# Fetching the scales of a weight chunk in one or two transfers, with new order tables

**Profiler page.** One profiled execution on the slowest core, in us unless ns is written; L12 is line 12 of the kernel. 1 busy time (PEld: TensorE's weight loads), 2 busy tenths in 40 slices (PEclk: granted clock), 3 DMA queues, 4 the chain that ended last, 5 costly groups with the idle time before them and its releaser, 6 DMA issues. The chain is left out here.

```text
span 534.0 us, 5774 instructions
## 1 busy us (share of the span) xinstructions
PE 474.5 (89%) x1556; PEld 281.9 (53%) x1556; DVE 426.6 (80%) x635; ACT 363.7 (68%) x634; POOL 307.8 (58%) x293
## 2 busy tenths in 40 slices
PE   8358987779999989989999997999999589999994
PEld 5112444445456554554565554556665256788882
DVE  4687999898898999988999999879898695444442
ACT  4984694256899976858878967759976352555551
POOL 3146656455788556846866876748463564444540
PEclk9778998869999999999999997999999999999999
DMA  4367564421545444223543531313332410100001
GB/s 151 103 221 227 176 214 123 129 69 53 176 129 152 126 120 129 94 62 118 167 130 120 181 108 51 106 61 96 125 98 80 135 57 1 39 1 1 2 0 39
DMA packets 34564, 55.73 MB, mean 104 GB/s; under 512 B 5562, under 2 KB 11626, under 8 KB 34532
## 3 DMA queue, kind: packets, MB, share of 16 engines
q1 hardware_dynamic: 34532, 55.36, 33.8%
HBM read 54.00 MB, written 1.35 MB: 104 GB/s over the span
## 5 line engine op out<-in xcount | busy, mean ns | idle before, releaser
L914 POOL TENSOR_TENSOR hC<-hs,rows_bc 128x512 f32<-128x512 f32 x128 | 167.0, 1311 | 91.8 <-DVE hs L1042 52.8
L611 PE MATMUL U<-xT,wr 128*128 128x512 f32 (+1 forms) x696 | 189.4, 421 | 4.7 <-DVE act_t L1141 2.3
L611 PEld LDWEIGHTS U<-xT,wr 128*128 128x128 f32 (+1 forms) x696 | 131.0, 190 | 52.9 <-issue 16.7
L548 PE MATMUL Y<-hC,id_sb 128*128 128x512 f32 x256 | 133.4, 632 | 26.9 <-POOL hC L914 26.4
L1042 DVE TENSOR_TENSOR_SCAN hs<-dA,BU 128x512 f32<-128x512 f32 x112 | 136.1, 1215 | 7.1 <-ACT dA L771 1.4
L771 ACT ACTIVATE dA<-delta,nA 128x255 f32<-128x255 f32 x256 | 111.4, 498 | 41.7 <-DVE hs L1042 41.1
L677 ACT ACT_TABLE_LOAD x83 | 106.5, 1283 | 2.2 <-PEq L1248 0.7
L548 PEld LDWEIGHTS Y<-hC,id_sb 128*128 128x128 f32 x256 | 47.6, 197 | 83.7 <-POOL hC L914 51.3
L1033 DVE TENSOR_TENSOR BU<-DU,rows_bc 128x512 f32<-128x512 f32 x112 | 77.9, 696 | 8.3 <-DMA rows_bc<-rows 1.3
L646 PE MATMUL DN<-act_t,w_sb 128*128 128x512 f32 (+1 forms) x168 | 81.1, 607 | 1.5 <-issue 1.2
L922 POOL TENSOR_TENSOR wr<-w_sb,wr 128x512 fp32r<-128x512 f32 (+2 forms) x50 | 53.1, 1062 | 10.9 <-ACT wr L839 10.0
(11 more groups left out here) (133 smaller groups left out, 470.4 us busy)
## 6 DMA issues: line engine op xcount, KB each, us to landing
rows_bc<-rows SPq DMA_DIRECT2D x128, 256.0 KB, 3.5
cbs<-rows SPq DMA_DIRECT2D x10, 256.0 KB, 3.4
...
sp_q<-in_ctxT SPq DMA_DIRECT2D x4, 256.0 KB, 4.0
...
pk<-in_pkG SPq DMA_DIRECT2D x4, 256.0 KB, 4.1
```

Source lines behind the costliest of these rows:

```text
L548: nc.tensor.matmul(Y[:, :], id_sb[:, :], hC[:, u % RC, :, :], start=False, stop=(n == DS - 1)).then_inc(y_done, 1)
L611: mm = nc.tensor.matmul(bank[0:rows, :], wr[:, fi % RW, w, 2 * which + hk, 0:rows], xT[:, k % 2, v, hk, :], start=(hk == 0 and n == 0), st ...
L914: nc.gpsimd.tensor_tensor(hC[:, u % RC, :, :], hs[:, u % RH, :, :], rows_c, ALU.mult).then_inc(hc_ready, 1)
```

**Timings so far.**

| what | value |
|---|---|
| time, median of 3 runs | 534.94 us (534.24 to 535.85) |
| the profiled execution, its own time | 535.83 us |
| span of its profile | 534.0 us |
| PE (TensorE matmul) busy | 474.5 us, 89% |
| DVE (VectorE) busy | 426.6 us, 80% |
| ACT (ScalarE) busy | 363.7 us, 68% |
| POOL (GpSimd) busy | 307.8 us, 58% |

**Computes.**

```python
def step(state, xs):                       # recurrence, both layers
    d_t, B_t, C_t, u_t = xs
    dA = jnp.exp(d_t[..., None] * A)
    state = state * dA + (d_t * u_t)[..., None] * B_t[:, None, :]
    y_t = jnp.einsum('ben,bn->be', state, C_t)
    return (state, y_t)
...
def dequant_nvfp4(W_packed, scales, block=BLOCK_SIZE):
    low = W_packed & 15
    high = W_packed >> 4 & 15
    idx = jnp.stack([low, high], axis=-1).reshape(N, -1)
    vals = NVFP4_LUT[idx]
    K = vals.shape[1]
    vals = vals.reshape(N, K // block, block) * scales[:, :, None]
    return vals.reshape(N, K)
Wg = dequant_nvfp4(gate_W_packed, gate_scales)   # 2048 x 256
Wu = dequant_nvfp4(up_W_packed, up_scales)       # 2048 x 256
Wd = dequant_nvfp4(down_W_packed, down_scales)   # 256 x 2048
gate = jnp.einsum('th,nh->tn', xt, Wg)
up = jnp.einsum('th,nh->tn', xt, Wu)
gelu = jnp.tanh(0.7978845608028654 * (gate + 0.044715 * gate ** 3)) * gate * 0.5 + gate * 0.5
out = jnp.einsum('tn,hn->th', gelu * up, Wd)
...
x = x + jnp.tanh(g_xattn[0]) * _L0_xattn_ref(ctx_1024, _layernorm(x), ...)
x = x + jnp.tanh(g_ffn[0]) * _L0_ffn_ref(_layernorm(x), ...)
x = x + jnp.tanh(g_xattn[1]) * _L1_xattn_ref(ctx_1024, _layernorm(x), ...)
x = x + jnp.tanh(g_ffn[1]) * _L1_ffn_ref(_layernorm(x), ...)
```

**Patch.** The scales of a chunk go to 128 partitions, each of 8 rows to 16 of them. Before, eight transfers did it, one for each row. After, a gate or up chunk has one transfer and a down chunk two, whose source repeats each row 16 times by a step of zero. VectorE waits for the new count. The order tables of TensorE, ScalarE, GpSimd and VectorE are made anew, with the same steps in another order; the table of SyncE stays as it is.

```diff
-                for g in range(P // 16):
-                    part = slice(16 * g, 16 * g + 16)
-                    if m < 2:
-                        sp.dma_start(qs[part, :], s_in[g:g + 1, :].broadcast_to([16, QC])).then_inc(ld_q, 16)
-                    else:
-                        s_in = scale[16 * cc:16 * cc + 16, :].rearrange("(t g) h -> g t h", t=2)
-                        sp.dma_start(qs[part, :].rearrange("p (t h) -> p t h", t=2),
-                                     s_in[g:g + 1, :, :].broadcast_to([16, 2, H])).then_inc(ld_q, 16)
+                if m < 2:
+                    sp.dma_start(qs[:, :], s_in.unsqueeze(1).broadcast_to([P // 16, 16, QC])).then_inc(ld_q, 16)
+                else:
+                    for t in range(2):
+                        s_in = scale[16 * cc + t * 8:16 * cc + t * 8 + 8, :]
+                        sp.dma_start(qs[:, t * H:(t + 1) * H], s_in.unsqueeze(1).broadcast_to([P // 16, 16, H])).then_inc(ld_q, 16)
...
-                dve.wait_ge(ld_q, (1 + P // 16) * 16 * (n + 1))
+                dve.wait_ge(ld_q, 16 * sum(2 if d < GU else 3 for d in deq_order[:n + 1]))
```

```diff
-        deq.7 unit.120-121 input.122 deq.11 scan.122 mul.3.11 unit.123 input.124 mul.3.12 scan.124 unit.125 input.126
-        mul.3.13 scan.126 unit.127 chain.3.1.gate mul.3.14 chain.3.1.x mul.3.15 chain.3.1.lo mul.4.0 post.3.1
+        unit.117 input.118 mul.3.10 scan.118 unit.119 deq.7 mul.3.11 unit.120-121 input.122 deq.11 mul.3.12 scan.122
+        unit.123 mul.3.13 unit.124-125 mul.3.14 unit.126-127 mul.3.15 chain.3.1.gate chain.3.1.x post.3.1 chain.3.1.lo
...
-        chain.3.1.T down.3.13 up.3.15 down.3.14 chain.3.1.nT down.3.15 up.4.0 post.3.1 up.4.1 down.4.0 up.4.2 down.4.1
...
-        down.4.8 up.4.10 down.4.9 up.4.11 down.4.10 up.4.12 down.4.11 up.4.13 down.4.12 up.4.14 down.4.13 up.4.15
+        sum.125-127 down.3.14 chain.3.1.T down.3.15 post.3.1 chain.3.1.nT up.4.0 up.4.1 up.4.2 down.4.0 up.4.3
...
+        up.4.10 down.4.8 up.4.11 down.4.9 up.4.12 down.4.10 up.4.13 down.4.11 up.4.14 down.4.12 up.4.15 down.4.13
         down.4.14 down.4.15 post.4.1
```

More of the change, by code:

```diff
@@ L121 @@
     "tensor": """
[L122 to L136, removed]
@@ L137 @@
-        sum.103-106 up.3.5 sum.107-108 down.3.4 up.3.6 down.3.5 up.3.7 down.3.6 sum.109-111 down.3.7 up.3.8
-        chain.3.0.T sum.112 up.3.9 sum.113-114 up.3.10 sum.115 chain.3.0.nT down.3.8 down.3.9 sum.116 down.3.10
-        sum.117-119 up.3.11 sum.120-121 up.3.12 sum.122 down.3.11 up.3.13 sum.123-125 up.3.14 sum.126-127 down.3.12
-        chain.3.1.T down.3.13 up.3.15 down.3.14 chain.3.1.nT down.3.15 up.4.0 post.3.1 up.4.1 down.4.0 up.4.2 down.4.1
-        up.4.3 down.4.2 up.4.4 down.4.3 up.4.5 down.4.4 up.4.6 down.4.5 up.4.7 down.4.6 up.4.8 down.4.7 up.4.9
@@ L142 @@
-        down.4.8 up.4.10 down.4.9 up.4.11 down.4.10 up.4.12 down.4.11 up.4.13 down.4.12 up.4.14 down.4.13 up.4.15
+        prep.0.in0 prep.0.in1 fold.0 fold.1 fold.2 fold.3 fold.4 prep.0.x prep.0.dt0 prep.0.dt1 sum.0-10 prep.1.in0
+        prep.1.in1 sum.11 prep.1.x keep.13-14 prep.1.dt0 sum.12 keep.15 sum.13 keep.16 sum.14-15 prep.1.dt1 keep.17
+        chain.0.0.T sum.16 keep.18 sum.17 keep.19 chain.0.0.nT keep.20 sum.18-19 keep.21-22 sum.20-21 chain.0.0.logits
+        keep.23-24 sum.22-23 keep.25-26 sum.24-25 keep.27-28 sum.26-27 keep.29-30 sum.28-29 keep.31-32 sum.30-31
@@ new lines @@
+        keep.33 chain.0.1.T sum.32 keep.34 sum.33 chain.0.1.nT sum.34 chain.0.1.logits up.1.0 sum.35 route.1.1 sum.36
+        up.1.1 prep.2.in0 sum.37-39 prep.2.in1 sum.40-42 down.1.0 prep.2.x up.1.2 sum.43-45 down.1.1 sum.46-47 up.1.3
+        chain.1.0.T sum.48 prep.2.dt0 sum.49 up.1.4 prep.2.dt1 down.1.2 down.1.3 up.1.5 chain.1.0.nT sum.50-54
+        down.1.4 chain.1.0.logits sum.55 up.1.6 down.1.5 sum.56-57 up.1.7 down.1.6 sum.58 up.1.8 sum.59-60 down.1.7
+        up.1.9 sum.61 down.1.8 up.1.10 down.1.9 sum.62 up.1.11 sum.63 down.1.10 chain.1.1.T sum.64-65 up.1.12
@@ new lines @@
+        chain.1.1.nT down.1.11 sum.66 chain.1.1.logits up.2.0 sum.67-69 down.1.12 route.2.1 up.2.1 post.1.1 sum.70-71
+        prep.3.in0 sum.72 prep.3.in1 up.2.2 sum.73-76 prep.3.x down.2.0 up.2.3 sum.77-78 down.2.1 down.2.2 sum.79
+        up.2.4 chain.2.0.T down.2.3 prep.3.dt0 sum.80 prep.3.dt1 up.2.5 chain.2.0.nT sum.81-82 down.2.4 sum.83 up.2.6
+        sum.84 down.2.5 sum.85-87 up.2.7 sum.88 down.2.6 sum.89-90 up.2.8 sum.91 down.2.7 up.2.9 sum.92 down.2.8
+        sum.93-95 up.2.10 down.2.9 up.2.11 down.2.10 up.2.12 chain.2.1.T sum.96 down.2.11 sum.97-99 chain.2.1.nT
@@ new lines @@
+        sum.100 down.2.12 up.3.0 post.2.1 sum.101-103 up.3.1 down.3.0 up.3.2 down.3.1 up.3.3 down.3.2 sum.104 up.3.4
+        down.3.3 sum.105-107 up.3.5 down.3.4 up.3.6 sum.108 down.3.5 sum.109-111 up.3.7 chain.3.0.T down.3.6 up.3.8
+        sum.112 up.3.9 chain.3.0.nT down.3.7 sum.113-115 down.3.8 up.3.10 sum.116 down.3.9 up.3.11 down.3.10
+        sum.117-119 down.3.11 up.3.12 sum.120-121 up.3.13 down.3.12 sum.122 up.3.14 sum.123-124 down.3.13 up.3.15
+        sum.125-127 down.3.14 chain.3.1.T down.3.15 post.3.1 chain.3.1.nT up.4.0 up.4.1 up.4.2 down.4.0 up.4.3
@@ L143 @@
+        down.4.1 up.4.4 down.4.2 up.4.5 down.4.3 up.4.6 down.4.4 up.4.7 down.4.5 up.4.8 down.4.6 up.4.9 down.4.7
+        up.4.10 down.4.8 up.4.11 down.4.9 up.4.12 down.4.10 up.4.13 down.4.11 up.4.14 down.4.12 up.4.15 down.4.13
         down.4.14 down.4.15 post.4.1
@@ L145 @@
     "scalar": """
[L146 to L170, removed]
+        prep.0.in0 prep.0.in1 fold.0 fold.1 fold.2 prep.0.c11 prep.0.u0 prep.0.x fold.3 fold.4 prep.0.dt0 prep.0.dt1
@@ new lines @@
+        prep.0.ln z.0.2 decay.0-6 z.0.3 decay.7-8 prep.0.s1a decay.9-16 prep.1.u0 prep.1.u1 split.0 split.1 prep.1.x
+        decay.17-20 prep.1.dt0 decay.21 prep.1.dt1 prep.1.ln chain.0.0.norm decay.22-26 chain.0.0.hi chain.0.0.exp
+        decay.27-38 chain.0.1.norm decay.39 chain.0.1.hi z.1.2 decay.40 chain.0.1.exp decay.41 tanh.1.0 split.2 z.1.3
+        route.1.1 decay.42 split.3 decay.43-44 prep.2.u0 decay.45-47 prep.2.u1 tanh.1.1 decay.48-49 prep.2.x decay.50
+        split.4 decay.51 tanh.1.2 decay.52-53 tanh.1.3 split.5 decay.54 prep.2.dt0 chain.1.0.norm decay.55 tanh.1.4
@@ new lines @@
+        split.6 prep.2.dt1 decay.56-58 prep.2.ln split.7 chain.1.0.hi decay.59-60 tanh.1.5 chain.1.0.exp split.8
+        decay.61 tanh.1.6 decay.62-63 tanh.1.7 split.9 decay.64 tanh.1.8 split.10 decay.65-66 split.11 tanh.1.9
+        tanh.1.10 split.12 decay.67-68 split.13 decay.69 tanh.1.11 decay.70 chain.1.1.norm decay.71 split.14
+        chain.1.1.hi decay.72 tanh.1.12 decay.73 chain.1.1.exp decay.74 tanh.2.0 split.15 post.1.0 route.2.1 decay.75
+        split.16 decay.76-78 prep.3.u0 tanh.2.1 z.2.2 z.2.3 prep.3.u1 decay.79 split.17 decay.80-82 tanh.2.2 prep.3.x
@@ new lines @@
+        decay.83-84 tanh.2.3 split.18 decay.85-86 split.19 tanh.2.4 prep.3.dt0 chain.2.0.norm prep.3.dt1 tanh.2.5
+        decay.87 split.20 decay.88 chain.2.0.hi prep.3.ln split.21 decay.89-91 tanh.2.6 decay.92-94 split.22 tanh.2.7
+        decay.95-96 tanh.2.8 split.23 decay.97-98 split.24 decay.99 tanh.2.9 decay.100-101 tanh.2.10 split.25
+        decay.102-103 tanh.2.11 split.26 split.27 decay.104 tanh.2.12 chain.2.1.norm decay.105 chain.2.1.hi
+        decay.106-107 post.2.0 decay.108 split.28 tanh.3.0 tanh.3.1 split.29 decay.109 tanh.3.2 split.30 z.3.2 z.3.3
@@ new lines @@
+        tanh.3.3 split.31 decay.110-112 tanh.3.4 split.32 decay.113 tanh.3.5 split.33 decay.114-116 tanh.3.6 split.34
+        tanh.3.7 split.35 decay.117 tanh.3.8 chain.3.0.norm split.36 decay.118-119 split.37 decay.120 chain.3.0.hi
+        tanh.3.9 decay.121 tanh.3.10 decay.122-124 tanh.3.11 split.38 split.39 decay.125 tanh.3.12 split.40 decay.126
+        tanh.3.13 split.41 decay.127 tanh.3.14 split.42 tanh.3.15 split.43 post.3.0 chain.3.1.norm chain.3.1.hi
+        tanh.4.0 split.44 dsplit.4.0 tanh.4.1 split.45 tanh.4.2 split.46 dsplit.4.1 tanh.4.3 split.47 dsplit.4.2
@@ L171 @@
+        tanh.4.4 split.48 dsplit.4.3 tanh.4.5 split.49 dsplit.4.4 tanh.4.6 split.50 dsplit.4.5 tanh.4.7 split.51
+        dsplit.4.6 tanh.4.8 split.52 dsplit.4.7 tanh.4.9 split.53 dsplit.4.8 tanh.4.10 split.54 dsplit.4.9 tanh.4.11
+        split.55 dsplit.4.10 tanh.4.12 split.56 dsplit.4.11 tanh.4.13 split.57 dsplit.4.12 tanh.4.14 dsplit.4.13
+        tanh.4.15 dsplit.4.14-15 post.4.0
     """,
     "gpsimd": """
-        fold.1 fold.2 fold.3 fold.4 rsqrt.0.z out.0-13 split.0 out.14-15 split.1 out.16-18 rsqrt.0.0 out.19-32
@@ L174 @@
[L174 to L187, removed]
+        fold.1 fold.2 fold.3 fold.4 rsqrt.0.z out.0-11 split.0 out.12-15 split.1 out.16-17 rsqrt.0.0 out.18-33
@@ new lines @@
+        rsqrt.0.1 out.34 rsqrt.1.z out.35-36 split.2 out.37 split.3 out.38-42 mul.1.0 out.43 mul.1.1 out.44-45 split.4
+        out.46-47 mul.1.2 out.48-49 split.5 rsqrt.1.0 mul.1.3 out.50-51 split.6 out.52 mul.1.4 out.53-55 split.7
```

(64 more changed lines are left out.)

**Forecast.** Before the last big block of products, VectorE and SyncE's queue set the pace, not TensorE. Gains of 1.8 + 0.8 + 0.7 = 3.3 us there and 2 us elsewhere took 534.9 to 529.6 us; predicted 529.5, range 524 to 535.

**Effect.** New time over old: 1.0091, so slower.

The changed kernel took 539.65 us (median of 4 runs, 538.21 to 540.10) against 534.59 us before; the ratio is 1.0091, with a 95% interval from 1.0058 to 1.0124. Timed once more in another set of runs, it gave 1.0077 (1.0051 to 1.0102). The change made the kernel slower by 0.8 to 0.9%, some 4 to 5 us.

The account below looks back on a forecast made before the run.

Parts of the forecast that it names:

- Eight issues become one: On SyncE's queue, per chunk: the eight scale issues take 3.67 us; the change removes seven, or six for a down chunk.
- The large transfer lands in 3.5 us: Scales of a chunk: one 256 KB transfer lands like the rows' broadcast of that size, in 3.5 us at the median.
- 3.9 had been forecast: Chunk with codes issued at 412.85: VectorE starts about 0.43 + 3.5 = 3.9 us later, instead of 5.7 us.
- VectorE's waits for scales would go and be gained: Three waits before the last big block of products give 3.3 us; a quarter of the other 9 us gives 2 us.
- a gain of 1.8 us: Chunk with codes issued at 412.85, after 3.27 us of VectorE idleness: unpacking starts 1.8 us sooner.
- The new lag of the last stage: Last stage's products start in another lag; up to 1 us of tail waits may go or come elsewhere, counted as nothing.
- The way to the other side: Full stages: tables put work before unready inputs, transfer waits behind codes; loses some 3 us, 538 us; any slower outcome 0.12.

**Why the prediction was wrong.**

I had forecast 529.5 us and a gain of 5.3, by scales that land sooner. The kernel took 539.65 us against 534.59 (ratio 1.0091, 1.0058 to 1.0124).

**The main cause is twofold: the new transfers land later than the eight small ones, and the new order tables lengthen the last stage.** The new transfers with the old tables are slower by 0.39% (1.0010 to 1.0068); the new tables with the old transfers are slower by 0.38% (1.0004 to 1.0072); both together by 0.77% (1.0051 to 1.0102) in a second timing of the changed kernel. So the two parts add, as far as these intervals tell.

**Eight issues become one: right, and it freed SyncE.** 3.67 us of issue became 0.62. The prediction took this for the limit of the landing.

**The large transfer lands in 3.5 us, as the rows' broadcast of 256 KB does: wrong, and the step that failed first.** For the last chunk of up weights, VectorE started 5.7 us after the issue of the codes before, 5.9 us in the changed kernel, and 6.4 us with the new transfers and the old tables, where 3.9 had been forecast. The rows' broadcast gives one row to 128 partitions; the scales' gives 8 rows to 16 each, and that difference was overlooked. When the scales were fetched from one row for all 128 partitions, with the old tables and seven of eight rows of scales left out, the same bytes were there 4.4 us after the issue of the codes (still 0.5 us more than forecast), VectorE's waits for scales fell from 15.1 to 8.4 us, and the kernel took 0.9958 of before (0.9932 to 0.9984). So a large transfer could gain 0.4%, and the form of the source turned it into a loss of 0.4%. With an eighth of the bytes, from one row as well, it was 0.9912 (0.9879 to 0.9946).

What the form does is seen in the trace: each two-level transfer has 8 packets fewer than a one-row transfer of the same bytes, and it updates its semaphore 9 times, not 16. This fits a transfer that runs on 8 DMA engines, each with twice the bytes; which engine took which packet, the trace doesn't tell, so it is inferred. The Trainium skill's page "DMA: Bandwidth & Descriptors", section "Why a DMA increments its semaphore by 16 and not by 1", states the rule: the number of engines is the largest up to 16 that divides the slowest dimension larger than one of both patterns, and for a transfer issued by SyncE the increments of the engines left out are written at once. By that rule a slowest dimension of 8 gives 8 engines, hence 8 updates and one for the rest, and the trace agrees: 9 updates, and in the last up chunk one of them comes 1.5 us after the issue of the codes and the others not before 2.6 us. A rival stays open: the one-row source also reads one row of memory where the two-level source reads eight. No run fetched eight rows in one transfer with 16 updates.

**VectorE's waits for scales would go and be gained, 3.3 us in the stretch before the last stage and 2 us elsewhere: half of the waits went, and nothing was gained.** They fell from 13.7 to 6.8 us, by the tables and not by the transfers (7.6 us with the new tables and the old transfers, 15.1 us with the new transfers and the old tables; there the largest of them, counted as a gain of 1.8 us, grew from 3.27 to 4.00 us). In exchange VectorE's own work grew from 426.6 to 434.7 us with the same 635 instructions. For one operation with two inputs in SBUF, seven times per kernel, the reason is seen: it takes 0.69 us with GpSimd idle and 1.66 us beside a GpSimd instruction, and the median of the seven rose from 693 to 1639 ns, which is 2.9 of the 8.1 us. The Trainium skill's page "SBUF — State Buffer", section "Who interferes with whom", says that such an operation and a GpSimd instruction that reads SBUF contend for a shared port, which is locked by one of them at a time. The trace agrees roughly: the operation of 1.66 us began with 1.11 us of a GpSimd instruction still to run, and 1.11 + 0.69 is 1.80. This longer work was not the main loss: with the order of before put back from the last sum of the third recurrence on, VectorE was still busy 435.4 and 434.3 us in two profiles, and that kernel took 1.0012 (0.9986 to 1.0037) and 1.0031 (1.0002 to 1.0059) of before. That it is what kept the shorter waits from being a gain is argued; no run took it away alone.

**The new lag of the last stage counted as nothing: wrong, and the second step that failed.** With three up products ahead of the first down product, three down products are left at the end, and TensorE waits 1.95 us for a split twice, not once. And an up product and two down products that used to fill the last chain of the recurrence were done ahead of it, so TensorE stood idle for 3.24 us there. Behind that the granted clock was at 0.50 in one profile, so that three up products took 10.88 us in place of 8.28; in a second profile of the same kernel it stayed at 1.00 there and was 0.67 from 520 to 530 us. From its first up product to the end of the span the last stage took 80.0 and 79.7 us in these two profiles, against 76.6 before. With the old order put back from the last sum of the third recurrence on, it took 78.0 and 78.2 us, and the kernel was at 1.0012 and 1.0031 of before in two sets, where the changed kernel was at 1.0091 and 1.0077. So the end of the tables carries most of what the tables lose, and what is left is about what the transfers lose; a small loss in their middle isn't ruled out. How the loss at the end divides among the second wait, the idle chain and the clock isn't shown: with only the order inside the last stage put back, two up products ahead of the first down product, the kernel was at 1.0025 (0.9993 to 1.0057).

**The way to the other side, tables that place work wrongly while the transfer lands no sooner, 538 us, was named, with 0.12 for any slower outcome.** It came close in the time, but not in its reasons. The transfer did land no sooner, yet not because it stood behind the codes: the one-row transfer stood behind them too and was there after 4.4 us. And the tables lost at the end of the recurrence and of the last stage, by work done ahead, and not by work placed ahead of something not yet ready in the full stages. The error was to count a table made anew as nothing without reading its end: the diff shows the third up product and the missing products at the chain.
